# Both halves of a query-key group loaded in the even step, ahead of the shift rows

**Profile.** One profiled execution on the slowest core, in us unless ns is written; L12 is line 12 of the kernel. 1 busy time (PEld: TensorE's weight loads), 2 busy tenths in 40 slices (PEclk: granted clock), 3 DMA queues, 4 the chain that ended last, 5 costly groups with the idle time before them and its releaser, 6 DMA issues.

```text
span 1146.7 us, 33735 instructions
## 1 busy us (share of the span) xinstructions
PE 995.7 (87%) x10494; PEld 712.1 (62%) x10494; DVE 826.4 (72%) x2302; ACT 693.0 (60%) x1801; POOL 650.0 (57%) x1020
## 2 busy tenths in 40 slices
PE   3799999999989845299989888988999999868997
PEld 2466666666656724177767666766566665656886
DVE  5488878788894635178878788876777777648775
ACT  1277778777775411045556588766566666645775
POOL 8767778777773574600047678508866872323443
PEclk9999989899996577699999899999999999979999
DMA  5866678876782011102233211204655562044551
GB/s 143 175 148 126 127 141 170 178 158 135 151 206 85 17 50 42 48 24 78 77 90 106 63 35 31 54 5 88 136 119 113 124 138 46 2 169 153 187 198 35
DMA packets 81458, 119.67 MB, mean 104 GB/s; under 512 B 16720, under 2 KB 62704, under 8 KB 80288
## 3 DMA queue, kind: packets, MB, share of 16 engines
q1 hardware_dynamic: 66704, 85.24, 31.6%
q0 software_dynamic: 9472, 27.27, 8.2%
q10 hardware_dynamic: 5136, 5.31, 2.4%
HBM read 80.75 MB, written 36.18 MB: 102 GB/s over the span
## 4 chain that ended last, share of the span: by engine, by line
PE 58%; DVE 14%; issue 8%; DMA 8%; another core or an unknown queue 5%; ACT 3%; POOL 2%; SPq 2%; DVEq 0%; POOLq 0%; ACTq 0%
DMA QK<-heads_qk_parts 5%; PE heads_ps_pv L992 4%; PE cross_ps_max L960 3%; PE heads_ps_max L970 3%; PE experts_ps_gu L2488 3%; PE cross_ps_max L970 3%; PE cross_ps_pv L992 3%; DVE heads_neg_max L772 2%; PE experts_ps_gu L2490 2%; PE experts_ps_y L2509 2%; PE experts_ps_gu L2489 2%; PE experts_ps_y L2510 2%; PE experts_ps_hT L2496 2%; PE heads_ps_out L1054 1%
## 5 line engine op out<-in xcount | busy, mean ns | idle before, releaser
L772 DVE TENSOR_REDUCE heads_neg_max<-heads_ps_max 128x4 f32<-128x512 f32 x256 | 171.9, 683 | 48.5 <-PE heads_ps_max L970 45.7
L844 ACT ACTIVATE heads_E<-heads_ps_exp 128x512 f32<-128x512 f32 x256 | 150.4, 603 | 32.1 <-PE heads_ps_pv L992 25.8
L2182 POOL DMA_INDIRECT experts_gathered<-experts_y_dram,experts_index x64 | 62.9, 983 | 118.3 <-DMA experts_y_dram<-experts_y_sb 97.4
L970 PE MATMUL heads_ps_max<-QK 48*128 48x128 bf16 x1024 | 103.4, 226 | 16.1 <-DMA QK<-heads_qk_parts 12.3
L2404 ACT ACTIVATE experts_act_out<-experts_ps_gu 128x256 f32<-128x256 f32 x110 | 42.5, 386 | 123.3 <-PE experts_ps_gu L2490 70.9
L2509 PE MATMUL experts_ps_y<-experts_down,experts_hT_hi 128*128 (+1 forms) x220 | 70.0, 338 | 50.9 <-DVE experts_hT_lo L2308 27.4
L772 DVE TENSOR_REDUCE cross_neg_max<-cross_ps_max 128x4 f32<-128x512 f32 x128 | 86.7, 684 | 36.8 <-PE cross_ps_max L970 36.3
L974 PE MATMUL heads_ps_exp<-QK 50*128 50x128 bf16 x1024 | 105.2, 226 | 0.0
L970 PEld LDWEIGHTS heads_ps_max<-QK 48*128 48x128 bf16 x1024 | 59.2, 97 | 62.0 <-issue 23.8
L844 ACT ACTIVATE cross_E<-cross_ps_exp 128x512 f32<-128x512 f32 x128 | 76.6, 599 | 31.3 <-PE cross_ps_exp L974 15.8
L992 PE MATMUL heads_ps_pv<-heads_E,heads_V 128*32 128x128 f32 x2048 | 87.8, 292 | 0.0
(11 more groups left out here) (323 smaller groups left out, 3189.6 us busy)
## 6 DMA issues: line engine op xcount, KB each, us to landing
experts_share<-experts_cT_dram SPq DMA_DIRECT2D x7, 2304.0 KB
heads_qk_parts<-heads_parts POOLq DMA_DIRECT2D x32, 384.0 KB, 4.5
QK<-heads_qk_parts SPq DMA_DIRECT2D x64, 192.0 KB
QK<-heads_qk_parts SPq DMA_DIRECT2D x64, 128.0 KB
cross_qk_parts<-cross_parts POOLq DMA_DIRECT2D x16, 384.0 KB, 4.3
QK<-cross_qk_parts SPq DMA_DIRECT2D x32, 192.0 KB
experts_xs_dram<-load_stats SPq DMA_DIRECT2D x26, 192.0 KB, 2.9
experts_xs<-experts_xs_dram SPq DMA_DIRECT2D x78, 64.0 KB
```

What stands on the lines that cost most here:

```text
L772: nc.vector.tensor_reduce(neg_max[(t.k + MA) % 2][:, half, heads.start:heads.stop], ps_max[:, u % 2, :].rearrange("q (h k) -> q h k", h=HU ...
L844: nc.scalar.activation(E[:, half, heads.start:heads.stop, :], ps_exp[:, u % 2, :].rearrange("k (h q) -> k h q", h=HU), ACT.Exp, scale=scal ...
L970: last_max = nc.tensor.matmul(ps_max[:, u % 2, i * S:(i + 1) * S], QK[q_of][rows, 0, h, max_of], QK[q_of][rows, 1, h, max_of], start=not m ...
L2182: pool.indirect_dma_start(gathered[n % GATHERS][:], None, y_dram[h], bass.IndirectOffsetOnAxis(index[:, choice, b:b + 1], 0)).then_inc(loa ...
```

**Timings so far.**

| | before |
|---|---|
| time, median of 3 runs | 1152.23 us |
| lowest and highest | 1135.1 and 1153.99 us |
| profiled execution, its own time | 1148.8 us |
| span of its trace | 1146.7 us |
| PE, DVE, ACT, POOL busy | 87%, 72%, 60%, 57% |
| PE on the chain that ended last | 58% |
| DMA on the chain that ended last | 8%, of which QK<-heads_qk_parts 5% |

**Computes.**

```python
x = x + _L0_attn_ref(_layernorm(x), ...)            # 16 heads of 8, 4 of them for keys and values
x = x + _L0_xattn_ref(_layernorm(x), ctx, ctx, ...) # 16 heads of 8
x = x + _L0_ffn_ref(_layernorm(x), ...)             # 8 experts, top 2, and a shared one
x = x + _L1_attn_ref(_layernorm(x), ...)            # 16 heads of 64, keys and values averaged, bias by distance
x = x + _L1_xattn_ref(_layernorm(x), ctx, ctx, mask, ...)
x = x + _L1_ffn_ref(_layernorm(x), ...)

# an attention with heads of 8
attn = softmax(einsum('bhsd,bhtd->bhst', Q, K) / sqrt(8))
out = einsum('bhst,bhtd->bhsd', attn, V).transpose(0, 2, 1, 3).reshape(B, S, H * 8) @ w_o.T + b_o
```

**Modification.** In an even step SyncE now issues all six transfers of a group, first half and second, under the waits that stood ahead of the first half; and it does so before that step's shift rows instead of behind them. In an odd step it issues only shift rows. Transfers, sizes, semaphores and their counts are the same; nothing changes on the other engines.

```diff
             def emit(t):
+                if t.k % 2 == 0 and t.has(-2 * LA, 2 * NG_ALL - 2 - 2 * LA):
+
+                    p = slot(t, LA)
+                    if opening is not None and t.k == -2 * LA:
+                        sp.wait_ge(opening.ones_placed, 16 * HALVES * RING)
+                    sp.wait_ge(qk_stored[p % 2], t.pair(16, LA, 1))
+                    apart(sp, t, turns_sp)
+                    need(sp, exp_scored, t.batch(UNITS))
+                    apart(sp, t, turns_sp)
+                    for half in range(HALVES):
+                        row = 0
+                        for lo, hi in WINDOWS:
+                            n = (hi - lo) * HD
+                            source = bass.AP(qk_dram[p], half * HH * GT, [[H * GT, n], [(PARTS + lo) * D * GT, 2], [1, HH * GT]])
+                            sp.dma_start(QK[p][half * BASE + row:half * BASE + row + n].rearrange("r c h t -> r c (h t)"), source).then_inc(qk_placed[p], 16)
+                            row += n
                 if t.has(1 - MA, NB_ALL - MA):
 
                     p, j = (t.k + MA - 1) // G % RING, (t.k + MA - 1) % G
@@
                     for i in range(SHIFT):
                         at = ROWS + i
                         sp.dma_start(QK[p][at:at + BASE + 1:BASE, 0, :, j * S:j * S + S], turned[i:SHIFT * H:SHIFT, :]).then_inc(shift_placed[(t.k + MA - 1) % 2], 16)
-                if t.has(-2 * LA, 2 * NG_ALL - 1 - 2 * LA):
-
-                    p, half = slot(t, LA), t.k % 2
-                    if half == 0:
-                        if opening is not None and t.k == -2 * LA:
-                            sp.wait_ge(opening.ones_placed, 16 * HALVES * RING)
-                        sp.wait_ge(qk_stored[p % 2], t.pair(16, LA, 1))
-                        apart(sp, t, turns_sp)
-                        need(sp, exp_scored, t.batch(UNITS))
-                        apart(sp, t, turns_sp)
-                    row = 0
-                    for lo, hi in WINDOWS:
-                        n = (hi - lo) * HD
-                        source = bass.AP(qk_dram[p], half * HH * GT, [[H * GT, n], [(PARTS + lo) * D * GT, 2], [1, HH * GT]])
-                        sp.dma_start(QK[p][half * BASE + row:half * BASE + row + n].rearrange("r c h t -> r c (h t)"), source).then_inc(qk_placed[p], 16)
-                        row += n
```

**After the run.**

| | before | after |
|---|---|---|
| time, median of 10 runs each | 1146.69 us | 1178.93 us |
| lowest and highest | 1135.1 and 1153.99 us | 1173.22 and 1192.0 us |
| span of the trace | 1146.7 us | 1179.0 us |
| mean granted TensorE clock in the trace | 0.935 | 0.918 |

The change makes the kernel slower: the ratio is 1.03, with a 95% interval of 1.0263 to 1.0337. (The 1152.23 us shown ahead was the median of the first three runs of before; ten give 1146.69.) Every ratio here, with its interval, compares only the runs that lie within 1.5% of the fastest of their kernel, so it can differ a little from the ratio of the medians.

The account below looks back on a forecast made before the run. The prediction took TensorE to set the pace in the heads stage; -12.3 us of load waits, +4 us for late shift rows and +2 us at the starts made about -6 us, so 1146 us, range 1131 to 1162 us.

Parts of the forecast that it names:

- The loads hold TensorE up by 12.3 us, and nearly all of it should go: Heads stage: first maxima wait 12.3 us in 11 waits for their group's transfers; issuing the late half earlier removes nearly all.
- The load is released about when the step begins: Even steps of heads: loads go out about at step begin, shift rows needed two steps, 9.9 us, later; most arrive in time.
- Some rows are late by a fraction of a microsecond, 4 us: Busiest stretches of heads: some shift rows behind six transfers come slightly late, taking 4 us off the gain.
- One half lands in some 4.4 to 7 us, both in 7 to 10 us: Loads into the QK tile, ahead of the shift rows: estimated landing times of one half and of both.
- 2 us at both starts of the pipeline: Both pipeline starts: the first shift rows now wait for the third group's store, costing 2 us in all.
- the sum: Whole kernel: -12.3 + 4 + 2, about -6 us, giving 1146 us.
- The strongest way to the other side: Heads: rows 1 us late behind both halves in 32 even steps, 32 us, 1172 us; slower by over 2% had chance 0.11.

**Why the prediction was wrong.**

The main cause of the measured outcome: in the changed order SyncE comes to a group's loads before GpSimd's store of that group has landed, waits there, and holds back the shift rows that stand behind the loads in its program; the rows then also queue behind both halves' data, and TensorE waits for them. With that one wait taken away and the order, sizes and steps of the change kept (the loads read the copy of the group before, which had long landed), the kernel took 1143.0 us against 1143.71 us of the kernel before, ratio 1.0013 (0.9969 to 1.0058), where the change as made took 1178.93 us against 1146.69 us, ratio 1.03 (1.0263 to 1.0337).

- **"The loads hold TensorE up by 12.3 us, and nearly all of it should go": right as a wait, wrong as time.** TensorE's waits for the loads into the QK tiles fell to 0.8 us. But with both halves loaded in the even step behind the shift rows, where the loss is absent, the waits for these transfers fell to 0.9 us as well and the kernel was no faster, ratio 1.0033 (0.9992 to 1.0074). 7.8 us of waits for shift rows had taken their place. A wait's total was taken for a gain, and the next constraint behind it was not looked for.
- **"The load is released about when the step begins": this step failed, and it carried the forecast.** The forecast had rows late by hardly anything because the loads ahead of them would go out at once. What releases the loads is GpSimd's store of the group. SyncE waited 5.3 us for stores between 40 and 350 us before, and 71.9 us after, in 25 times. Before, SyncE came to a load only behind that step's shift rows, and for these it waited 114.3 us in 60 times in the same stretch; by then the store had nearly always landed. In one case of the changed kernel the store landed 12.45 us after ScalarE began on the group's queries and keys: 5.84 us until GpSimd's split was done and the store issued, 6.61 us to land.
- **"Some rows are late by a fraction of a microsecond, 4 us": mis-sized.** TensorE waited 32.8 us for rows, in 15 waits; the longest, 7.9 us, is that of the start. In the same case the rows went out 3.6 us after they were ready and took another 7.58 us to land, while TensorE came to them 7.6 us after they were ready.
- **"One half lands in some 4.4 to 7 us, both in 7 to 10 us": misread, and right by luck.** The times were read from the last line of the QK tile's view, but the trace gives no landing time for the loads into it. The line is that of two transfers out of the tile's buffer in a later stage (before):

```profile
L1544 SPq DMA_DIRECT2D experts_cT_dram<-QK x2: 394/402/410, 1009.4 to 1056.7; - x2
...
DMA to landing us min/median/max: 1.8/4.4/7.0
```

  Two loads on the chain of the kernel before took 7.86 and 6.11 us. Rows behind both halves landed after 7.58 us in the case told here, within the estimate.
- **"2 us at both starts of the pipeline": mis-sized.** The first scores with shift rows of the first layer came 8.5 us later, as the first rows waited for the third group's store and then behind its loads; in the cross stage TensorE waited 1.6 us for its first rows. With the rows ahead of the loads again in the first step that has rows, and the rest of the change kept, the kernel took 1166.59 us against 1143.71 us, ratio 1.0206 (1.0102 to 1.031).
- **Not in the sum: the clock.** Between 60 and 345 us the granted clock fell from 1.00 to 0.50 seven times, each time during a wait for shift rows or within 1.5 us of its end; before, it fell twice. The three large groups of matmuls of the stage were busy 14.6 us longer than before for the same work. TensorE's idle time ahead of the first maxima alone grew by 19.8 us.
- **The strongest way to the other side**, rows 1 us late behind both halves in each of 32 even steps, for 1172 us, had the right place and almost the size, though it was 15 waits and not 32. Its mechanism, data queued in front alone, is refuted: with the same 768 KB in front of the rows, but one step later, when SyncE waited only 24.4 us for stores, the kernel took 1139.07 us against 1144.25 us (four runs).

The parts of the change showed no loss alone. With one half a step ahead of the rows, the ratio to the kernel before was 1.0014 (0.9961 to 1.0068), though SyncE waited 85.3 us for stores; with both halves together behind the rows it was 1.0033. The whole loss takes the early wait for the store, the rows behind it and the doubled data. With the waits first, then the rows, then both halves, a ratio of 1.0132 (1.0049 to 1.0214) stayed. The late rows on the chain of that run were those of the next step, behind the same loads; but with the rows ahead of the waits they stood there too and nothing was lost, so this part of the account stays open.

The Trainium skill, "DMA: Bandwidth & Descriptors", section "Anatomy of one DMA — SWDGE (gpsimd) path", says that a wait on a semaphore is served by the issuing sequencer before the transfer is handed on, not by the DMA engines. The trace agrees: rows ready at 203.71 us were issued at 207.28, behind loads whose store landed at 204.76.

What else stays open: how much of the 3% is the start and how much the steady steps, since the intervals overlap; and what the lower clock cost apart from the waits that it follows, which was not tried separately.

**What to carry to other kernels.**

Before a transfer is moved up in an engine's program, look for every wait ahead of it, not only the one that should go, and for when its producer has landed at the new place; a wait that costs nothing where it stands can hold up everything behind it one place further up. Keep small transfers with a close deadline (here 4 KB of shift rows) ahead of large ones in the same queue, or bring the large ones to a point where their data is known to be there. And the wait that a busy engine shows for one transfer is not yet a gain: with both halves loaded together but behind the shift rows, waits of 12.3 us fell to 0.9 us and nothing was won, as 7.8 us of waits for another transfer took their place.

**What the runs showed of the hardware.**

The clock's answer to waits of a few microseconds was larger than I had thought. Around one wait of TensorE for shift rows, of 4.37 us, stretches of 2 us of the changed kernel read (busy us and instructions of PE, PEld, DVE, ACT, POOL, granted clock, DMA share, GB/s):

```profile
210.00:212.00 2.00, 1.31 (x13) 0.66 (x11) 1.55 (x6) 1.41 (x5) 1.93 (x5) 1.00 0.97 126
212.00:214.00 2.00, 0.00 (x0) 0.00 (x0) 1.40 (x5) 0.35 (x2) 1.75 (x3) 0.78 1.00 229
214.00:216.00 2.00, 0.32 (x8) 0.35 (x8) 0.00 (x0) 0.00 (x0) 1.73 (x4) 0.50 0.55 195
216.00:218.00 2.00, 2.00 (x35) 1.25 (x34) 0.73 (x2) 0.73 (x2) 1.68 (x3) 0.50 0.74 170
218.00:220.00 2.00, 2.00 (x20) 1.27 (x17) 0.95 (x2) 0.87 (x2) 2.00 (x5) 0.51 0.98 164
220.00:222.00 2.00, 2.00 (x26) 1.37 (x27) 1.51 (x4) 1.76 (x4) 0.60 (x1) 1.00 0.82 164
```

TensorE stands still from 211.3 to 215.7 us, the granted clock falls to 0.50, its lower level of 1.2 GHz, and stays there until about 220 us, although TensorE is busy again from 215.7 us on. A wait of 4.4 us is thus followed by some 4 us of work at the lower clock. The Trainium skill, "TensorE: Matmul & The Clock Gate", section "HAM oscillation — how this bites in real kernels", tells of the same pattern, waits for transfers after which the next matmuls run at half the clock, again and again. The trace agrees: between 60 and 345 us the mean granted clock is 0.92, against 0.98 before and 0.98 in the run whose loads did not have to wait for their store.
